# A fused transformer kernel: another order for the small pieces at the ends of rounds, another form of one reduction, and a load in two parts

**Trace summary.** The page is one execution under the profiler, slowest core; times in us unless marked ns, Lnnn a source line. Parts: engine busy times, 40 slices in busy tenths (PEclk is TensorE's granted clock), DMA queues, the critical chain, the costliest instruction groups (busy, mean ns, idle before and its releaser), DMA issues.

```text
span 3618.5 us, 54341 instructions
## 1 busy us (share of the span) xinstructions
PE 3328.0 (92%) x18016; PEld 1832.0 (51%) x18016; DVE 2600.6 (72%) x6107; ACT 1717.7 (47%) x2183; POOL 2175.9 (60%) x1595
## 2 busy tenths in 40 slices
PE   5998999999999999999999999999999999999996
PEld 4774445444455445544454445544455445554443
DVE  6877776776767676776767767676767767676774
ACT  4774444444444444444454444444444444444443
POOL 3224766666566666666566655666666565666563
PEclk9999999999999999999999999999999999999998
DMA  2222112121222112212122112211122112221211
GB/s 91 85 87 83 47 52 91 46 56 44 60 75 58 44 52 71 70 50 52 41 88 55 52 36 73 76 48 46 44 93 54 46 46 73 65 64 44 52 34 36
DMA packets 348761, 215.37 MB, mean 60 GB/s; under 512 B 201081, under 2 KB 301561, under 8 KB 347449
## 3 DMA queue, kind: packets, MB, share of 16 engines
q1 hardware_dynamic: 338976, 177.29, 18.8%
q10 hardware_dynamic: 9504, 34.61, 2.4%
HBM read 173.68 MB, written 37.03 MB: 58 GB/s over the span
## 4 chain that ended last, share of the span: by engine, by line
PE 77%; DVE 11%; issue 5%; ACT 4%; DMA 2%; POOL 0%; SPq 0%; DVEq 0%; ACTq 0%; POOLq 0%
PE sc L562 24%; PE pv L576 23%; PE mxp L546 8%; PE sc L523 8%; DVE junk L995 4%; PE sc L593 3%; PE sc L584 3%; ACT q_hi L763 2%; DMA v_scratch<-st_val 2%; PE sc L600 2%; PE sc L607 1%; DVE q_lo L985 1%; DVE xtok L886 1%; DVE acc L1015 1%; PE sc L534 1%
## 5 line engine op out<-in xcount | busy, mean ns | idle before, releaser
L1142 POOL TENSOR_TENSOR acc<-acc,probs 128x512 f32<-128x512 f32 x1024 | 1459.3, 1431 | 598.2 <-ACT probs L812 503.4
L995 DVE CUSTOM_DVE_ANT_0 junk<-mxp,c_all 128x512 f32<-128x512 f32 x2048 | 1323.8, 684 | 485.9 <-PE mxp L546 481.3
L812 ACT ACTIVATE probs<-sc 128x1024 f32<-128x1024 f32 x1024 | 1043.9, 1026 | 670.6 <-PE sc L562 655.7
L576 PE MATMUL pv<-probs,v_slot 128*64 128x512 f32 x4096 | 935.4, 598 | 0.0
L1015 DVE TENSOR_TENSOR acc<-acc,probs 128x512 f32<-128x512 f32 x512 | 609.9, 1191 | 48.9 <-POOL acc L1135 14.9
L546 PE MATMUL mxp<-k_hi,q_hi 64*128 64x512 f32 x2048 | 491.0, 471 | 134.5 <-DVE mx L995 129.3
L576 PEld LDWEIGHTS pv<-probs,v_slot 128*64 128x64 f32 x4096 | 271.3, 136 | 531.8 <-issue 474.3
L1135 POOL TENSOR_TENSOR acc<-probs 128x512 f32<-128x512 f32 x256 | 323.9, 1287 | 335.7 <-ACT probs L812 335.6
L562 PE MATMUL sc<-q_hi,k_hi 64*128 64x512 f32 x2048 | 447.6, 426 | 41.8 <-ACT st_val L770 23.3
L562 PE MATMUL sc<-q_row,k_row 64*128 64x512 f32 x2048 | 422.2, 400 | 8.2 <-DMA q_row<-m_hi 8.1
L546 PEld LDWEIGHTS mxp<-k_hi,q_hi 64*128 64x128 f32 x2048 | 203.6, 189 | 440.8 <-issue 282.3
(11 more groups left out here) (179 smaller groups left out, 3497.1 us busy)
## 6 DMA issues: line engine op xcount, KB each, us to landing
c_all<-c_scratch SPq DMA_DIRECT2D x128, 512.0 KB, 6.0
v_scratch<-st_val ACTq DMA_DIRECT2D x64, 512.0 KB, 3.4
v_slot<-v_scratch SPq DMA_DIRECT2D x64, 512.0 KB, 4.7
rb<-reciprocal_scratch SPq DMA_DIRECT2D x256, 128.0 KB, 3.0
q_row<-m_hi SPq DMA_DIRECT2D x1024, 0.5 KB, 2.0
w_raw<-in_W_qkv SPq DMA_DIRECT2D x64, 128.0 KB, 2.8
hid<-route_scratch SPq DMA_DIRECT2D x8, 1024.0 KB, 6.8
w_raw<-in_W_r SPq DMA_DIRECT2D x64, 64.0 KB, 2.7
```

The lines of the kernel that those rows point to most:

```text
L576: last = nc.tensor.matmul(pv[64 * h:64 * h + 64, :], v_slot[:, s, kt, 64 * h:64 * h + 64], probs[:, i, h, :], start=(kt == 0), stop=(kt == 7))
L812: nc.scalar.activation(probs[:, step % 4, :, :], sc[:, r:r + 2, :], ACT.Exp, scale=SCALE).then_inc(exp_done, 1)
L995: nc.vector.tensor_tensor_reduce(junk[:, (at + h) % 3, :], mxp[:, (at + h) % 3, :], c_all[:, s, h, c * HALF:(c + 1) * HALF], -1.0, 3.0e38, ...
L1142: nc.gpsimd.tensor_tensor(acc[:, half, h, :], acc[:, half, h, :], probs[:, i, h, :], ALU.add).then_inc(add_done[half][h], 1)
```

**Old kernel.**

| what | before |
|---|---|
| median of 3 runs (lowest to highest) | 3620.19 us (3609.97 to 3628.22) |
| the profiled execution: its own time, its span | 3620.3 us, 3618.5 us |
| mean granted TensorE clock, share of full speed | 0.979 |
| busy: PE (TensorE matmul) | 3328.0 us, 92% |
| busy: DVE (VectorE) | 2600.6 us, 72% |
| busy: POOL (GpSimd) | 2175.9 us, 60% |
| busy: ACT (ScalarE) | 1717.7 us, 47% |
| chain that ended last | PE 77%, DVE 11%, issue 5%, ACT 4%, DMA 2% |

**Reference program.**

```python
qkv = h @ W_qkv[i]                       # q, k, val: 16 heads of 64
kr = (r @ W_r[i]).reshape(s_len, H, DH)
AC = jnp.einsum('bqhd,bkhd->bhqk', q + u, k)
BD = jnp.einsum('bqhd,khd->bhqk', q + v, kr)
prob = jax.nn.softmax((AC + BD) * inv_sqrt_d, axis=-1)
vec = jnp.einsum('bhqk,bkhd->bqhd', prob, val).reshape(b, s_len, H * DH)
h = layer_norm(h + vec @ W_o[i], ln1_g[i], ln1_b[i])
ff = jax.nn.relu(h @ W_ff1[i] + b_ff1[i]) @ W_ff2[i] + b_ff2[i]
h = layer_norm(ff, ln2_g[i], ln2_b[i])
...
x = x + s * g                            # g: the gate, computed ahead of the layers
```

**Patch.** The pieces are put at other round ends and in another order. "proj" is spread over rounds 0, 1 and 2 (two, one, one) and comes ahead of "sum"; "op" goes from round 2 to round 3. To keep that order useful for the maxima, the four projections of a unit are now query, key, key, query. `POST` and `VALUES` get other places, and the statistics and the normalisation of the first layer norm go two rounds later, with its "b" pieces further behind. The halves of the maxima are combined by one `tensor_reduce` over the last axis where a `tensor_tensor` of two operands did it. A unit's values are loaded in two transfers of four tiles, each with a semaphore of its own, the first of which waits for only half of the stored tiles. The load of `w_o` goes one unit later.

```diff
-POST = {(0, 3): [("t", 0), ("t", 1)], (1, 1): [("b", 0), ("b", 1)],
-        (1, 3): [("f1", 0), ("f1", 1), ("f1", 2), ("f1", 3)], (2, 3): [("f1", 4), ("f1", 5), ("f1", 6), ("f1", 7)],
-        (3, 1): [("f2", 0)], (3, 3): [("f2", 1)], (4, 1): [("t", 2), ("t", 3)], (4, 3): [("b", 2), ("b", 3)]}
-VALUES = {(5, 1): (0, 2), (5, 2): (2, 3), (5, 3): (3, 7), (6, 0): (7, 8), (6, 1): (8, 10), (6, 2): (10, 11),
-          (6, 3): (11, 15), (7, 0): (15, 16)}
+POST = {(1, 1): [("t", 0), ("t", 1)], (2, 1): [("b", 0), ("b", 1)], (2, 2): [("f1", 0), ("f1", 1)],
+        (2, 3): [("f1", 2), ("f1", 3)], (3, 1): [("f1", 4), ("f1", 5), ("f1", 6)], (3, 2): [("f1", 7), ("f2", 0)],
+        (3, 3): [("f2", 1)], (4, 1): [("t", 2), ("t", 3)], (5, 1): [("b", 2), ("b", 3)]}
+VALUES = {(5, 3): (0, 2), (6, 0): (2, 3), (6, 1): (3, 6), (6, 2): (6, 8), (6, 3): (8, 10), (7, 0): (10, 11),
+          (7, 1): (11, 14), (7, 2): (14, 16)}
...
             out = []
+            if n + 1 < UNITS:
+                out += [("proj", 4 * (n + 1) + o) for o in ((0, 1), (2,), (3,), ())[r]]
             if r == 0 and n:
                 out.append(("sum", 2 * n - 1))
             if r == 2:
                 out.append(("sum", 2 * n))
-                if n:
-                    out += [("op", 2 * n - 2), ("op", 2 * n - 1)]
-            if r < 2 and n + 1 < UNITS:
-                out += [("proj", 4 * (n + 1) + 2 * r), ("proj", 4 * (n + 1) + 2 * r + 1)]
+            if r == 3 and n:
+                out += [("op", 2 * n - 2), ("op", 2 * n - 1)]
             out += extra
             return [(4 - len(out) + i, *use) for i, use in enumerate(out)]
...
-            def load_v(m):
+            def load_v(m, part):
                 s, p = m // PAIRS, m % PAIRS
+                ts = slice(4 * part, 4 * part + 4)
                 need(sp, pv_done, 4 * (m - 1))
                 for i in range(2):
-                    sp.wait_ge(v_out[i], 64 * (s + 1))
-                sp.dma_start(v_slot[:, m % 2, :, :], v_dram[s % 2].rearrange(
-                    "t k (a n) -> k t a n", n=128)[:, :, p, :]).then_inc(v_in[m % 2], 16)
+                    sp.wait_ge(v_out[i], 64 * s + 32 * (part + 1))
+                sp.dma_start(v_slot[:, m % 2, ts, :], v_dram[s % 2].rearrange(
+                    "t k (a n) -> k t a n", n=128)[:, ts, p, :]).then_inc(v_in[m % 2][part], 16)
...
                 if more:
-                    load_v(n + 1)
+                    load_v(n + 1, 0)
                 spread_sums(2 * n)
...
                 spread_reciprocals(2 * n)
+                if more:
+                    load_v(n + 1, 1)
                 if n + 3 < UNITS:
                     load_w(n + 3)
-                if s % 2 == 0 and s and p == 0:
+                if s % 2 == 0 and s and p == 1:
                     load_wo(s // 2)
...
-                w = 1 - o % 2
+                w = int(o in (1, 2))
...
-                if r == 0:
-                    pe.wait_ge(v_in[s], 16 * (n // 2 + 1))
+                if r < 2:
+                    pe.wait_ge(v_in[s][r], 16 * (n // 2 + 1))
...
-                    if s and (p, r) == (1, 0):
+                    if s and (p, r) == (1, 2):
                         ln_rsqrt(4 * s)
                         ln_rsqrt(4 * s + 1)
...
-                    if 0 < s < LAST and (p, r) == (5, 0):
+                    if 0 < s < LAST and (p, r) == (5, 2):
                         h_high(s + 1)
...
-                    nc.vector.tensor_tensor(m_hi[:, half, :, :], mx[:, half, :, :, 0], mx[:, half, :, :, 1],
-                                            ALU.min).then_inc(m_done, 1)
+                    nc.vector.tensor_reduce(m_hi[:, half, :, :], mx[:, half, :, :, :], AX, ALU.min).then_inc(m_done, 1)
...
-                    if s and (p, r) in ((1, 0), (4, 2)):
+                    if s and (p, r) in ((1, 2), (4, 2)):
                         for i in range(2):
                             ln_stats(4 * s + p // 4 * 2 + i)
-                    if s and (p, r) in ((1, 1), (4, 3)):
+                    if s and (p, r) in ((1, 3), (4, 3)):
                         for i in range(2):
                             ln_norm(4 * s + p // 4 * 2 + i)
...
```

More of the change, by code:

```diff
@@ L181, in build @@
         hi_done, lo_done = sem("proj_hi_done"), sem("proj_lo_done")
-        v_in = [sem("v_slot_loaded0"), sem("v_slot_loaded1")]
+        v_in = [[sem(f"v_slot_loaded{i}{part}") for part in range(2)] for i in range(2)]
         split_chain = sem("w_hi_done")
@@ L385, in _ @@
             load_w(2)
-            load_v(0)
+            load_v(0, 0)
+            load_v(0, 1)
             max_rows(0, 0)
@@ L758, in hi_half @@
                 act.wait_ge(proj, i + 1)
-                if o % 2 == 0:
+                if o in (1, 2):
                     nc.scalar.activation(k_hi[:, m % 2, cs], src, ACT.Copy).then_inc(hi_done, 1)
@@ L1064, in _ @@
                     head0_sums(n, r)
-                    if 0 < s < LAST and (p, r) == (5, 0):
+                    if 0 < s < LAST and (p, r) == (5, 2):
                         h_low(s + 1)
-                    if s == LAST and (p, r) == (5, 1):
+                    if s == LAST and (p, r) == (5, 2):
                         for half in range(2):
```

**After the run.** Run time went down by 1.6%.

The kernel after the change takes 3562.21 us (median; 3559.22 to 3562.34), the kernel before beside it 3620.97 us: ratio 0.9838, 95% interval 0.9813 to 0.9864. It is faster by 59 us, against a forecast of 155 us and outside its range. The profiled execution took 3562.12 us, its span is 3560.3 us, 58.2 us less than before.

What follows compares the result with a forecast made beforehand. The prediction took TensorE to bound the rounds and to lose its time at their ends. From 3620 us it subtracted 85 (gaps), 40 (layer norm) and 30 (values), giving 3465 us, range 3400 to 3540.

Steps and rivals of the forecast that it cites:

- The gaps (85 us): At round ends: with the sum last, two thirds of TensorE's 129.3 us wait for VectorE's maxima reduction is saved, about 85 us.
- The values (30 us): At round ends: at most three value pieces instead of four cut ScalarE's 40.0 us of waiting for stores; 30 us saved.
- The layer norm (40 us saved): "b" pieces two rounds later end TensorE's 50.0 us wait for normalisation; VectorE's norm work still delays maxima: 40 us saved.
- the output projection, moved into the same round 3: Failure case: round 3 VectorE-bound, two "op" additions delay maxima 3 us per unit, +192 us, about 3657 us; slower 0.04.
- The rest counted as nothing: The one-operand reduction of the maxima and the split load of values lie on nothing that waits long: no saving counted.

**Why the prediction was wrong.**

The forecast was 3465 us: 85 us saved in the gaps at the ends of rounds, 40 us in the layer norm, 30 us with the values. The change brought 59 us (3620.97 to 3562.21 us). **The main cause is the layer norm's normalisation: its wait was not taken away but moved, and it grew.** In the 14 rounds with a normalisation, two in each of seven stages, TensorE waited 45.7 us before and 96.7 us after. With three things undone that meet in the rounds with the normalisation (both halves in one round, a weight load right ahead of its use, GpSimd's weight split beside it), the kernel took 3492.37 us. That is 70 of the 97 us by which the forecast was missed.

- *The gaps (85 us): right in size, in part by luck.* A round's last piece went through ScalarE and then VectorE, and TensorE waited 129.3 us for the next reduction of the maxima, never over 1.2 us at a time. The prediction took two thirds of it as saved by putting the sum last. The small waits of this kind fell to 34 us, about 95 us less. But 46.3 us of the 129.3 stood behind something that the prediction priced at nothing: the minimum of two operands, which the same change turns into a reduction of one. In VectorE's list it comes right ahead of a reduction that frees a bank. Of the 128 before, 56 took over 0.3 us, 48 of them in rounds 0, and behind each of the 56 TensorE waited once more; behind the short ones in the units it never did. All but one of the rounds 0 with a long minimum took 13.8 us or more, and none with a short one took over 13.1 us. So the order of the pieces can be credited with some 49 us, and the rest belongs, as far as the trace shows, to the minimum. No run has one without the other. A plain unit went from 46.9 to 45.4 us: rounds 0, 1 and 2 became 1.6, 0.9 and 1.0 us shorter, and round 3, which took over the output projection, 2.0 us longer. Some was given back: projections spread over three rounds took 1.61 + 0.89 us of matmuls where two together took 2.32 us, and a sum behind a projection 1.01 us instead of 0.86; TensorE's busy time rose from 3328.0 to 3338.7 us.
- *The values (30 us): right in kind.* Four pieces at one round end made ScalarE wait for a store that it had just started. The 30 us were a share of the 40.0 us that ScalarE waited, which is not TensorE's time; TensorE's own wait behind it was 23.3 us and is gone after the change. With at most three pieces in the kernel before, and nothing else, the time fell by 39 us (3618.86 to 3579.66 us). In the profile 36 us of it lie in the rounds that lost or got a piece.
- *The layer norm (40 us saved): this step failed.* The prediction read 50.0 us of TensorE's wait for the normalised tokens and took 40 as saved by putting the transposes back two rounds behind, which left 10 us for the delay that VectorE's work for the norm brings to the maxima. Of the 50.0 us, 19.0 lay outside the units and stayed. And in the units TensorE needs something from VectorE in every round: the reduction that frees a bank for the next maxima. VectorE goes through its list in order, so 7 to 12 us of normalisation delay that reduction, whether or not a transpose waits as well. After the change TensorE stood still for 5.3 to 9.7 us in these rounds, 72.3 us in 11 of 14 under the name of the maxima; in the other three it waited 24.4 us under the name of a weight load. Before, its waits in the rounds with a normalisation were 45.7 us (30.9 for the tokens, 14.8 for the low parts of the queries, to which VectorE came late as well). So this term was 51 us of waiting more where the forecast had 40 us less: 91 of the 97 us. With only the first norm's places changed in the kernel before (and feed-forward pieces moved behind them), the wait for the tokens fell by 8.8 us, that for the maxima rose by 46.2 us, and the kernel was 21 us slower (3642.57 against 3621.72 us). The wait's name in the profile was that of the first one to ask, not that of the work that was too long.
- *Was it the output projection, moved into the same round 3?* The prediction saw its own failure there: the two additions that evict this projection would push back the maxima in every unit and end at 3657 us. They don't: a plain round 3 grew from 8.90 to 10.95 us, and the projection's matmuls alone take 1.91 us. In the rounds with a normalisation the additions stand behind it in VectorE's list. With the normalisation put behind them, the time didn't fall (3568.39 us). With the normalisation's two halves in two rounds it fell by 32 us (3530.09 us). And with the first norm in its new round of the kernel before, where no output projection comes, TensorE waited 5.5 to 5.6 us there, and 9.8 to 9.9 us beside GpSimd's weight split, about as it does after the change. So it is the amount of VectorE's work in one round, not what stands behind it.
- *Two collisions that the prediction put at nothing.* The load of `w_o` was moved to the unit in whose last round it is used: TensorE waited 24.4 us for it in 3 places, and with the load put back the time fell by 10.5 us, the rest being wait for the normalisation underneath. And the normalisation's new round is the one in which, in three stages, GpSimd splits the value weights: beside that it took 12.0 us instead of 6.8 to 7.9, and with the weight load put back TensorE waited 9.6 us in these three rounds and 5.3 to 5.5 us in the 11 others. No run moved the split alone. In the profile one scaling of 128 x 128 elements lasts 0.34 us at the median and up to 2.50 us there, about as long as one GpSimd instruction beside it (2.34 us). The Trainium skill (SBUF — State Buffer, section "Who interferes with whom") says that a VectorE `tensor_scalar` in its two-port mode and a GpSimd instruction exclude each other for the whole instruction; the trace agrees, though it doesn't show the mode: the four scalings took 6.33 us beside GpSimd's work and 1.11 us once GpSimd stood still.
- *The rest counted as nothing: right for the load, wrong for the minimum.* No wait for values carries weight after the load in two parts. The one-operand minimum took 21.8 us in all instead of 72.7. The prediction said that it lies on nothing that waits long; no single wait behind it was long, but there were 56, the 46.3 us above. For the rows made from it TensorE waits once, 8.3 us after the change and 8.1 us before.

The terms agree with the span: the waits for the maxima, the tokens, the values' evictions, the low parts of the queries and `w_o` were 129.3 + 50.0 + 23.3 + 16.9 + 0 = 219.5 us and are 109.6 + 19.0 + 0 + 0 + 24.4 = 153.0 us. With 10.7 us more of busy time that is 56 us, against a span shorter by 58.2 us.

Still open is the remaining 27 us between the forecast and the kernel with the three delays undone. In that kernel TensorE still waits some 2.6 us for the maxima in each of the 14 rounds, 37 us in all, which would cover it; no run with a finer split shows it.

**What to carry to other kernels.**

A wait in the profile names the consumer that asked first. Before its time is taken as saved by moving that consumer away, look for the next consumer of the same engine in the same round, and compare the length of the work with that engine's slack there. A long block of work on an in-order engine that others need every round costs less when it is cut up over rounds; moving its result's use away does not help. Here the two halves in two rounds still left 2.6 us of waiting in each place, where one block left 5.3 us or more. A short operation ahead of what another engine waits for counts as well: look at the longest of its group, not only at the median. When work is moved, list what else already runs in the new place on every engine, queues and shared ports included.

**What the runs showed of the hardware that was not expected.**

TensorE's clock followed its waits. After it had stood still for 9.66 us, the granted clock was 0.52 for the next stretch, the lower level of 1.2 GHz, and a pair of matmuls took 0.63 us instead of 0.40; so this wait cost some 2 us more than itself (4.55 us of matmuls at about half speed). The windows of that round in the kernel after the change (from:to, length, busy times, granted clock, DMA share, GB/s):

```profile
1570.80:1580.40 9.60, 0.00 (x0) 0.00 (x0) 9.36 (x17) 1.02 (x1) 4.55 (x3) 0.70 0.49 156
1580.40:1585.00 4.60, 4.55 (x22) 3.58 (x24) 3.23 (x10) 1.02 (x1) 0.77 (x1) 0.52 0.00 0
1585.00:1592.00 7.00, 7.00 (x39) 3.33 (x35) 4.68 (x7) 2.63 (x3) 4.58 (x4) 1.00 0.00 1
```

Half speed was also seen behind short waits. In the kernel before, two waits of 0.9 us close together, both for the maxima, came just ahead of half-speed matmuls (0.57 granted from 1213 to 1216 us):

```profile
1209.59 0.50 PE L546 MATMUL mxp<-k_hi,q_hi 64*128 64x512 f32 x2 [0.91 <-DVE mx L995]
...
1211.88 0.55 PE L546 MATMUL mxp<-k_hi,q_hi 64*128 64x512 f32 x2 [0.88 <-DVE mx L995]
1212.22 0.63 PE L562 MATMUL sc<-q_hi,k_hi 64*128 64x512 f32 x2
```

Nine of the rounds 0 in that profile took 15.4 us instead of 13.87 us; two did with fewer value pieces at a time, ten with the first norm's places alone (besides seven that got a fourth piece there), none after the change. All of these have both waits, but most rounds 0 with both stayed at 13.8 to 13.9 us, so what decides it is not shown. The Trainium skill (TensorE: Matmul & The Clock Gate, section "What's actually happening") says that the clock is granted by how busy TensorE has been; the 0.52 right after 9.66 us without a matmul agrees, and the short waits don't settle it.

The minimum over pairs of the maxima took less time with one operand than with two (tile `m_hi`; ns min/median/max):

```profile
L1001 DVE TENSOR_TENSOR m_hi<-mx x128: 166/168/1137, 276.7 to 3538.3; 128x8 fp32r<-128x8 f32 x128
```

```profile
L1005 DVE TENSOR_REDUCE m_hi<-mx x128: 170/170/173, 275.9 to 3481.3; 128x8 fp32r<-128x16 f32 x128
```

With two operands, 56 of the 128 took over 0.3 us and the longest 1.137 us; with one operand none was over 0.173 us, beside the same GpSimd work. The Trainium skill (SBUF — State Buffer, section "Who interferes with whom") says that a VectorE instruction with two SBUF inputs contends with a GpSimd instruction that reads SBUF, and that `tensor_reduce` never does; these rows agree.

What a long one does to TensorE is seen at the second of the two short waits above. VectorE at that time:

```profile
1210.09 1.13 DVE L1001 TENSOR_TENSOR m_hi<-mx 128x8 fp32r<-128x8 f32 x1
1211.14 0.68 DVE L995 CUSTOM_DVE_ANT_0 junk<-mxp,c_all 128x512 f32<-128x512 f32 x1
```

The minimum ran from 1210.09 us, beside a sum on GpSimd from 1209.90 to 1211.18 us, and the reduction that TensorE waits for began only behind it; TensorE went on at 1211.88 us.
